# One swap in ScalarE's order in the last phase of a graph network kernel

## The chip, the cores and the metric

The kernel runs on one core of one Trainium2 chip. The metric is the device time of one execution in microseconds. Three runs of the kernel before took 1665.27, 1667.57 and 1667.99 us, median 1667.57.

The engines of a core work in parallel and each works through its own instructions in order: TensorE (PE: matmuls; PEld: its weight loads), VectorE (DVE), ScalarE (ACT), GpSimd (POOL) and SyncE (SP), which here only issues transfers. An instruction can wait for a counting semaphore that another engine raises. What stands behind a waiting instruction on the same engine waits too.

## The reference

Two layers over 50,000 nodes with 128 features and 12,500 edges, sorted by their target node. All is 32-bit floating point. Cut to what matters:

```python
x = _layernorm(x + sage_two_layers(x, src, dst, ...))

q, k, v, e = x @ Wq + bq, x @ Wk + bk, x @ Wv + bv, edge_attr @ We + be   # 4 heads x 128
kj = k[src] + e
alpha = einsum('ehd,ehd->eh', q[dst], kj) / sqrt(128)
attn = segment_softmax(alpha, dst)
msg = (v[src] + e) * attn[:, :, None]
out = segment_sum(msg, dst) + (x @ Wskip + bskip)        # 512 wide
normed = (out - mean) * rsqrt(var + 1e-5) * ln_g + ln_b
lin = normed @ Wlin + blin                               # back to 128
x = _layernorm(x + elu(lin + x))
```

## The kernel before

The kernel has five phases with a barrier behind each: set-up, the dense part over all nodes (b), the edges of the first layer (a), the preparation of edge values (c), and the attention layer over the edges (d). Only phase d matters here. It takes the last third of the time.

Phase d takes the 12,500 edges in NT = 98 tiles of 128, one tile in a turn of a software pipeline. A turn `it` works on four tiles at once: tile a = it enters (its rows are gathered, transposed, and its attention scores computed), tile b = it - 10 has its messages summed, tile c = it - 11 is normalised and multiplied by Wlin, and tile d = it - 12 gets the ELU, the second normalisation and is written out. So turns 0 to 9 have only tile a, turns 12 to 97 are full, and turns 98 to 110 have no tile a. The order of the work is written out by hand in one function for each engine (`d_pe`, `d_act`, `d_dve`, `d_pool`, `d_sync`), each a loop over `it`. `after(engine, "name", j)` makes the engine wait until the step of that name has been done for tile j, and `live(j)` says whether tile j exists. Every seventh tile ends a group; the softmax of that group is done by VectorE in three of the following turns, between L1668 and L1680.

The lines that matter, in the order of their engine within a turn:

- ScalarE: L1489 copies the transposed rows of tile a; L1494 is the exponential for the ELU of tile d, written to `d_e`; L1500 normalises the 512-wide sum of tile c from PSUM into `d_on`; L1514 makes four scaled copies of the values of tile b (`d_vex`); L1519 and L1521 turn the variance of the second normalisation of tile d into its scale; L1526 copies the transposed `d_on` of tile c for TensorE; L1540 makes the output of tile d; L1545 and L1547 turn the variance of tile b into the scale that L1500 needs in the next turn.
- VectorE: L1638 adds the linear part and x of tile d; L1642 compares targets for tile b; L1648 makes the offset `d_nm` that L1500 needs; L1654 adds the edge values of tile b; L1658 (minimum and maximum of the ELU) reads `d_e`; L1662 adds x; L1664 and L1668 are the statistics of tile d; L1680 makes the offset from the scale of L1521; L1686 stands for four dot products of tile a, each read out by a second instruction; L1692 and L1696 are the statistics of tile b.
- TensorE: L1412 transposes tile a; L1419, L1421, L1432 and L1443 are 512-wide matmuls; L1438 transposes `d_on` of tile c; L1448 sums the messages of tile b; L1454 multiplies tile c by Wlin, from what L1526 copied.
- GpSimd: L1353 gathers rows of tile a (two gathers in a turn), L1366 adds a constant row, L1370 scatters the output of tile d.

`d_e` and `d_nm` are single buffers, `d_z` has two and `d_on` four.

Of the kernel before, what the change touches and what calls it, by code (L numbers as in the profile page):

```python
# [31 lines left out]
ACT = mybir.ActivationFunctionType  # L32
# [8 lines left out]
def gnn_kernel(nc, x, src, dst, edge_attr, Ws0, Wn0, b0, Ws1, Wn1, b1, Wq, bq, Wk, bk, Wv, bv, We, be,  # L41
# [26 lines left out]
    with ExitStack() as ctx:  # L68
        def sb(name, shape, dt=F32):
            return ctx.enter_context(nc.sbuf_tensor(name, shape, dt))  # L70
# [24 lines left out]
        neg1 = sb("neg1", [P, 1])  # L95
# [24 lines left out]
        def carve(n):  # L120
            a = carve_at[0]
            carve_at[0] += n
            assert carve_at[0] <= 2 * ROWS * P
            return big[:, a:a + n]
# [56 lines left out]
        d_z = [carve(D) for _ in range(2)]  # L181
        d_e, d_t = carve(D), carve(D)
# [45 lines left out]
        def step(name):  # L228
            if name not in steps:
                steps[name] = phase_scope[0].enter_context(nc.semaphore(name))  # L230
            return steps[name]
# [693 lines left out]
        def after(eng, name, j):  # L925

            if not isinstance(j, int) or j >= 0:
                eng.wait_ge(step(name), j + 1)
# [5 lines left out]
        def landed_before(eng, s, n):  # L934

            if not isinstance(n, int) or n > 0:
                eng.wait_ge(s, n * 16)
# [333 lines left out]
        def hs(t, h):  # L1271
            return t[:, h * D:(h + 1) * D]
# [4 lines left out]
        def live(j):  # L1277

            return 0 <= j < NT

        def ends_group(j):

            return live(j) and (j % GT == GT - 1 or j == NT - 1)

        def rows_in(g):

            return H * min(GT, NT - GT * g)
# [5 lines left out]
        def saved(eng, queues, n, c):  # L1293

            if c >= 0:
                k = c % n
                eng.wait_ge(queues[k], 16 * (saves(k, c, n, NT - 1) + saves(k, c, n, 0)))
# [184 lines left out]
        def d_act(act):  # L1482
            for it in range(D_TURNS):
                a, b, c, d = it, it - LAG, it - LAG - 1, it - LAG - 2

                if live(a):
                    after(act, "d_pT", a)
                    after(act, "d_pN", a - XT)
                    act.activation(d_xT[a % XT][:, 0:2 * P], TB[:, 0:2 * P], ACT.Copy).then_inc(step("d_xT"), 1)  # L1489

                if live(d):
                    after(act, "d_z", d)
                    after(act, "d_t", d - 1)
                    act.activation(d_e, d_z[d % 2], ACT.Exp, bias=neg1[:, 0:1]).then_inc(step("d_e"), 1)  # L1494

                if live(c):
                    after(act, "d_nm", c)
                    after(act, "d_pO", c - 4)
                    saved(act, dma_co, 4, c - 4)
                    act.activation(d_on[c % 4], OB[c % 2][:], ACT.Identity, scale=scr[c % 8][:, RS:RS + 1],  # L1500
                                   bias=d_nm).then_inc(step("d_on"), 1)

                if ends_group(a - 4):
                    g = (a - 4) // GT
                    n = rows_in(g)
                    after(act, "g_pat", g)
                    act.activation(d_at[:, H * GT * g:H * GT * g + n], GB[:, 2 * P:2 * P + n], ACT.Copy).then_inc(step("g_at"), 1)

                if live(b):
                    after(act, "g_at", b // GT)  # L1510
                    after(act, "d_vs", b)
                    after(act, "d_pN", b - 1)
                    for h in range(H):
                        t = act.activation(hs(d_vex, h), hs(VB, h), ACT.Copy, scale=d_at[:, H * b + h:H * b + h + 1])  # L1514
                    t.then_inc(step("d_vex"), 1)

                if live(d):
                    after(act, "d_bn2", d)
                    act.activation(d_lw2, d_mv2[:, 1:2], ACT.Ln, bias=eps[:, 0:1]).then_inc(step("d_ln2"), 1)  # L1519
                    after(act, "d_ln2", d)  # L1520
                    act.activation(d_rs2, d_lw2, ACT.Exp, scale=-0.5).then_inc(step("d_rs2"), 1)  # L1521

                if live(c):
                    after(act, "d_pO", c)
                    after(act, "d_pY", c - 1)
                    act.activation(d_onT, OTB[:], ACT.Copy).then_inc(step("d_onT"), 1)  # L1526

                if ends_group(a - 1):
                    g = (a - 1) // GT
                    n = rows_in(g)  # L1530
                    after(act, "g_sub", g)
                    act.activation(g_ex[0:n, :], g_d[0:n, :], ACT.Exp).then_inc(step("g_ex"), 1)
                if it == NT + 7:
                    act.wait_ge(step("f_d"), 1)
                    act.activation(f_e, f_d, ACT.Exp).then_inc(step("f_e"), 1)

                if live(d):
                    after(act, "d_nm2", d)
                    landed_before(act, dma_o[d % 4], d // 4)
                    act.activation(d_out[d % 4], d_w[d % 2], ACT.Identity, scale=d_rs2,  # L1540
                                   bias=d_nm2).then_inc(step("d_o2"), 1)

                if live(b):
                    after(act, "d_bn", b)
                    act.activation(d_lw, scr[b % 8][:, VAR:VAR + 1], ACT.Ln, bias=eps[:, 0:1]).then_inc(step("d_ln"), 1)  # L1545
                    after(act, "d_ln", b)
                    act.activation(scr[b % 8][:, RS:RS + 1], d_lw, ACT.Exp, scale=-0.5).then_inc(step("d_rs"), 1)  # L1547

            act.wait_ge(step("f_sw"), 1)
            for h in range(H):  # L1550
                t = act.activation(hs(f_vT, h), hs(f_T, h), ACT.Identity, scale=f_sw[:, h:h + 1], bias=f_mw[:, h:h + 1])  # L1551
            t.then_inc(step("f_vT"), 1)
            act.wait_ge(step("f_bn"), 1)
            act.activation(f_lw, f_mv[:, 1:2], ACT.Ln, bias=eps[:, 0:1]).then_inc(step("f_ln"), 1)
            act.wait_ge(step("f_ln"), 1)
            act.activation(f_rs, f_lw, ACT.Exp, scale=-0.5).then_inc(step("f_rs"), 1)
            act.wait_ge(step("f_nm"), 1)
            act.activation(f_on, VB[:], ACT.Identity, scale=f_rs, bias=f_nm).then_inc(step("f_on"), 1)
            act.wait_ge(step("f_pO"), 1)
            act.activation(f_onT, OTB[:], ACT.Copy).then_inc(step("f_onT"), 1)  # L1560
            act.wait_ge(step("f_z"), 1)
            act.activation(f_z1, f_z, ACT.Exp, bias=neg1[:, 0:1]).then_inc(step("f_z1"), 1)
            act.wait_ge(step("f_bn2"), 1)
            act.activation(f_lw2, f_mv2[:, 1:2], ACT.Ln, bias=eps[:, 0:1]).then_inc(step("f_ln2"), 1)
            act.wait_ge(step("f_ln2"), 1)
            act.activation(f_rs2, f_lw2, ACT.Exp, scale=-0.5).then_inc(step("f_rs2"), 1)
            act.wait_ge(step("f_nm2"), 1)
            act.activation(f_out, f_sum, ACT.Identity, scale=f_rs2, bias=f_nm2).then_inc(step("f_out"), 1)
# [213 lines left out]
        phase(a_sync, a_pool, a_pe, a_act, a_dve)  # L1782
        phase(c_sync, c_pool, c_pe, c_act, c_dve)
        phase(d_sync, d_pool, d_pe, d_act, d_dve)


# [26 lines left out]
```

## Time and profile before

| | |
|---|---|
| median of three runs | 1667.57 us |
| profiled execution | 1667.57 us |
| its span | 1665.2 us |
| TensorE matmuls busy | 1498.1 us (90%) |
| weight loads | 1034.3 us (62%) |
| VectorE | 1312.2 us (79%) |
| ScalarE | 1160.1 us (70%) |
| GpSimd | 1027.2 us (62%) |
| first and last L1500 (98 in all) | 1054.0 and 1624.6 us |

The span is the time from the first to the last instruction that the hardware profiler recorded. Busy time counts only the execution of an instruction, not its waiting. On ScalarE and VectorE an instruction may begin a little before the one ahead of it has ended, so start times and not ends are what is added up. In brackets behind an instruction stands how long its engine sat idle before it, and what ended that. The granted clock is a share of TensorE's full 2.4 GHz. The 98 turns with tile c lie between 1054 and 1625 us; the chain of the last results runs behind them to the end of the span.

### The profile page before, as it was taken

To read this page: it belongs to the slowest core of one execution; us is meant where nothing else is said; L and a number is where in the kernel's file an instruction comes from. 1 tells how busy PE (TensorE), PEld (TensorE's weight loads), DVE (VectorE), ACT (ScalarE), POOL (GpSimd) and SP (SyncE) were. 2 spreads that over 40 slices of the span, in tenths; PEclk is the share of its full clock that TensorE was granted. 3 is DMA by queue.
4 is the path that set the end of the run, shared out by engine and by line. 5 is a ranking of instruction groups with operands and counts; after the bars stand their busy time and mean duration, and the time that the engine had idled before them with its cause. 6 is when DMAs were issued, how large, how long until landed. Compare 5 with 4: busy or idle time off the path is not lost. (4 is left out here: it accounts for less than half of the span.)

```text
span 1665.2 us, 34140 instructions
## 1 busy us (share of the span) xinstructions
PE 1498.1 (90%) x7749; PEld 1034.3 (62%) x7749; DVE 1312.2 (79%) x6172; ACT 1160.1 (70%) x3146; POOL 1027.2 (62%) x1038
## 2 busy tenths in 40 slices
PE   4999999999999997999688885999999999999982
PEld 3777777777777775888455542555555555555541
DVE  5999999999999997666366664788888888888861
ACT  2899999999999996444255561577777777777772
POOL 3788888868888883775355535555565555655320
PEclk9999999999999998999799998999999999999995
DMA  2566566644444442333288872333333333333210
GB/s 77 143 161 162 151 158 159 161 147 146 151 147 147 150 147 80 92 92 80 81 268 272 267 238 85 94 91 90 90 92 90 89 89 89 90 89 90 62 37 5
DMA packets 178392, 205.98 MB, mean 124 GB/s; under 512 B 36561, under 2 KB 104620, under 8 KB 178276
## 3 DMA queue, kind: packets, MB, share of 16 engines
q1 hardware_dynamic: 149656, 166.88, 33.2%
q0 software_dynamic: 27200, 36.26, 9.7%
q10 hardware_dynamic: 1420, 1.60, 0.3%
q8 instruction: 37, 0.61, 0.2%
q14 instruction: 79, 0.65, 0.2%
HBM read 106.69 MB, written 106.49 MB: 128 GB/s over the span
## 5 line engine op out<-in xcount | busy, mean ns | idle before, releaser
L1353 POOL DMA_INDIRECT big<-x_tab,look x196 | 197.8, 1009 | 91.0 <-issue 41.0
L1370 POOL DMA_INDIRECT out_dram<-big,idx x98 | 99.5, 1015 | 216.8 <-DVE big L1686 127.8
L732 PE MATMUL pb<-MG_s,big 128*128 128x256 f32 x832 | 207.3, 392 | 26.3 <-ACT big L765 26.3
L732 PEld LDWEIGHTS pb<-MG_s,big 128*128 128x128 f32 x832 | 149.6, 189 | 128.5 <-ACT big L765 112.1
L741 ACT ACTIVATE big<-big 128x128 f32<-128x128 f32 x416 | 180.3, 482 | 0.0
L715 PE MATMUL pb<-Ws1c_s,big 128*128 128x128 f32 x832 | 161.8, 276 | 0.0
L714 PE MATMUL pb<-C_s,big 128*128 128x128 f32 x832 | 161.8, 276 | 0.0
L1103 POOL DMA_INDIRECT big<-h1e_tab,hidx x98 | 97.7, 996 | 103.6 <-PE pb L982 46.6
L863 POOL TENSOR_TENSOR big<-big,cl 128x512 f32<-128x512 f32 x104 | 133.5, 1284 | 38.6 <-DVE big L837 35.9
L1454 PEld LDWEIGHTS pb<-Wg_s,big 128*128 128x128 f32 x784 | 102.1, 192 | 53.0 <-ACT big L1526 36.8
L1686 DVE CUSTOM_DVE_ANT_0 big<-pb,big,zero 128x128 f32<-128x128 f32 x392 | 113.4, 342 | 26.4 <-PE pb L1443 26.0
L905 POOL DMA_INDIRECT look<-redirect,idx x98 | 114.1, 1164 | 29.6 <-issue 27.0
L331 POOL DMA_INDIRECT a_xs<-in_x_dram,idx x98 | 100.7, 1028 | 51.0 <-issue 36.4
L877 POOL DMA_INDIRECT redirect<-idx x98 | 111.6, 1138 | 29.9 <-issue 27.4
L715 PEld LDWEIGHTS pb<-Ws1c_s,big 128*128 128x128 f32 x832 | 127.3, 193 | 0.0
L1545 ACT ACTIVATE big<-big,eps 128x1 f32<-128x1 f32 x98 | 28.9, 294 | 141.1 <-DVE big L1696 141.1
L714 PEld LDWEIGHTS pb<-C_s,big 128*128 128x128 f32 x832 | 127.1, 193 | 0.0
L787 ACT ACTIVATE big<-pb,big 128x128 f32<-128x128 f32 x416 | 118.6, 368 | 11.9
L800 DVE CUSTOM_DVE_ANT_0 big<-pb,big,zero 128x128 f32<-128x128 f32 x416 | 120.4, 345 | 1.9 <-ACTq L257 1.9
L1154 PE MATMUL pb<-We_s,a_xs 128*128 128x512 f32 x196 | 99.3, 632 | 22.9 <-ACT c_ve L1186 22.2
L837 DVE SCALAR_TENSOR_TENSOR big<-pb,big 128x128 f32<-128x128 f32 x416 | 116.4, 342 | 0.0
L1514 ACT ACTIVATE big<-pb,big 128x128 f32<-128x128 f32 x392 | 111.3, 373 | 3.3 <-DVE pb L1654 1.5
(351 smaller groups left out, 4049.6 us busy)
## 6 DMA issues: line engine op xcount, KB each, us to landing
big<-in_x_dram SPq DMA_DIRECT2D x104, 256.0 KB
x_tab<-big SPq DMA_DIRECT2D x98, 256.0 KB
out_dram<-big SPq DMA_DIRECT2D x98, 256.0 KB, 2.1
ve_tab<-c_ve SPq DMA_DIRECT2D x98, 256.0 KB, 3.1
c_ve<-ve_tab SPq DMA_DIRECT2D x98, 256.0 KB, 2.8
h1e_tab<-a_rows SPq DMA_DIRECT2D x25, 256.0 KB, 2.6
x_tab<-a_rows SPq DMA_DIRECT2D x25, 256.0 KB, 2.4
big<-eT_tab SPq DMA_DIRECT2D x98, 64.0 KB, 1.9
```

Source lines behind the costliest of these rows:

```text
L714: pe.matmul(o, b_xT[(u - 1) % 2][:, r * P:(r + 1) * P], C_s[:], start=True, stop=False)
L715: t = pe.matmul(o, b_h1T[:, r * P:(r + 1) * P], Ws1c_s[:], start=False, stop=True)
L732: t = pe.matmul(o, b_x1T[:, r * P:(r + 1) * P], MG_s[:], start=True, stop=True)
L741: return act.activation(b_o[u % 2][:, r * D:(r + 1) * D], b_w[u % 2][:, r * D:(r + 1) * D], ACT.Identity, scale=brs3[:, r:r + 1], bias=b_n ...
L787: t = act.activation(b_x1[(u - 1) % 4][:, r * D:(r + 1) * D], PY[(u - 1) % 2][:, r * D:(r + 1) * D], ACT.Copy, bias=1.0, scale=brs1[:, r:r ...
L800: t = v.tensor_tensor_reduce(b_junk[:, r * D:(r + 1) * D], PMG[(u - 3) % 2][r // 2][:, (r % 2) * 256 + 128:(r % 2) * 256 + 256], b_x1[(u - ...
L837: t = v.scalar_tensor_tensor(out=b_z[(u - 3) % 2][:, r * D:(r + 1) * D], in0=PMG[(u - 3) % 2][r // 2][:, (r % 2) * 256:(r % 2) * 256 + 128 ...
L863: g.tensor_tensor(b_x1c[u % 2].rearrange("p (r d) -> p r d", r=R), b_x1[(u - 2) % 4].rearrange("p (r d) -> p r d", r=R), cl[:].rearrange(" ...
L877: g.indirect_dma_start(out=redirect, out_offset=bass.IndirectOffsetOnAxis(ap=where, axis=0), in_=rows, in_offset=None, bounds_check=N - 1, ...
L905: g.indirect_dma_start(out=look[:, 0, e:e + 1], out_offset=None, in_=redirect, in_offset=bass.IndirectOffsetOnAxis(ap=idx[:, SRC, e:e + 1] ...
L1353: g.indirect_dma_start(out=o, out_offset=None, in_=x1_tab, in_offset=bass.IndirectOffsetOnAxis(ap=look[:, a, j:j + 1], axis=0), bounds_che ...
L1686: t = v.tensor_tensor_reduce(hs(d_junk, h), hs(PB, h), d_x1d[a % XD], SCALE, zero[:, 0:1], ALU.mult, ALU.add, d_al[:, H * a + h:H * a + h ...
```

## The change

In the ScalarE function of phase d the block for tile c (the normalisation that writes `d_on`) and the block for tile d (the exponential that writes `d_e`) trade places. Nothing else is changed: the waits, the buffers and the other engines' orders are the same.

```diff
                     act.activation(d_xT[a % XT][:, 0:2 * P], TB[:, 0:2 * P], ACT.Copy).then_inc(step("d_xT"), 1)
 
-                if live(d):
-                    after(act, "d_z", d)
-                    after(act, "d_t", d - 1)
-                    act.activation(d_e, d_z[d % 2], ACT.Exp, bias=neg1[:, 0:1]).then_inc(step("d_e"), 1)
-
                 if live(c):
                     after(act, "d_nm", c)
                     after(act, "d_pO", c - 4)
                     saved(act, dma_co, 4, c - 4)
                     act.activation(d_on[c % 4], OB[c % 2][:], ACT.Identity, scale=scr[c % 8][:, RS:RS + 1],
                                    bias=d_nm).then_inc(step("d_on"), 1)
+
+                if live(d):
+                    after(act, "d_z", d)
+                    after(act, "d_t", d - 1)
+                    act.activation(d_e, d_z[d % 2], ACT.Exp, bias=neg1[:, 0:1]).then_inc(step("d_e"), 1)
 
                 if ends_group(a - 4):
```

On ScalarE, one ordinary turn of phase d of the kernel before, from the copy of the transposed rows to the last scale:

```order
L1489 ACTIVATE big<-pb 128x256
L1494 ACTIVATE big<-big,neg 128x128
L1500 ACTIVATE big<-pb,big 128x512
L1514 ACTIVATE big<-pb,big 128x128 x4
L1519 ACTIVATE big<-big,eps 128x1
L1521 ACTIVATE big<-big 128x1
L1526 ACTIVATE big<-pb 128x512
L1540 ACTIVATE big<-big 128x128
L1545 ACTIVATE big<-big,eps 128x1
L1547 ACTIVATE big<-big 128x1
```

The same turn in the changed kernel, where the swap shifts two line numbers: L1495 is the normalisation (L1500 before) and L1501 the exponential (L1494 before):

```order
L1489 ACTIVATE big<-pb 128x256
L1495 ACTIVATE big<-pb,big 128x512
L1501 ACTIVATE big<-big,neg 128x128
L1514 ACTIVATE big<-pb,big 128x128 x4
L1519 ACTIVATE big<-big,eps 128x1
L1521 ACTIVATE big<-big 128x1
L1526 ACTIVATE big<-pb 128x512
L1540 ACTIVATE big<-big 128x128
L1545 ACTIVATE big<-big,eps 128x1
L1547 ACTIVATE big<-big 128x1
```

The exponential has moved behind the normalisation, and both stay ahead of the four scaled copies. The orders of the other engines are the same in both kernels.

## Rows read from the trace of the kernel before

**Rows 1.** Stretches: start:end, length, PE, PEld, DVE, ACT, POOL busy, clock, DMA share, GB/s

```profile
1128.00:1560.00 432.00, 432.00 (x1781) 249.80 (x1780) 348.63 (x1484) 307.38 (x971) 251.87 (x288) 1.00 0.33 89
1560.00:1600.00 40.00, 34.55 (x139) 17.98 (x139) 29.41 (x100) 29.35 (x89) 11.24 (x16) 1.00 0.21 59
```

**Rows 2.** Timeline of ScalarE, one turn: start us, duration us, instruction, [idle before <-releaser]

```profile
1300.93 0.29 ACT L1545 ACTIVATE big<-big,eps 128x1 f32<-128x1 f32 x1 [1.50 <-DVE big L1696]
...
1301.63 0.39 ACT L1494 ACTIVATE big<-big,neg 128x128 f32<-128x128 f32 x1
1301.92 0.77 ACT L1500 ACTIVATE big<-pb,big 128x512 f32<-128x512 f32 x1
1302.58 1.14 ACT L1514 ACTIVATE big<-pb,big 128x128 f32<-128x128 f32 x4
1303.75 0.29 ACT L1519 ACTIVATE big<-big,eps 128x1 f32<-128x1 f32 x1
1304.08 0.20 ACT L1521 ACTIVATE big<-big 128x1 f32<-128x1 f32 x1
1304.19 0.58 ACT L1526 ACTIVATE big<-pb 128x512 f32<-128x512 f32 x1
```

**Rows 3.** Timeline of VectorE, the same turn

```profile
1300.71 0.18 DVE L1696 BATCH_NORM_AGGREGATE big<-big 128x2 f32<-128x6 f32 x1
...
1301.49 0.16 DVE L1648 SCALAR_TENSOR_TENSOR big<-big 128x1 f32<-128x1 f32 x1
1301.62 0.70 DVE L1654 TENSOR_TENSOR pb<-pb,c_ve 128x512 f32<-128x512 f32 x1
1302.23 0.28 DVE L1658 SCALAR_TENSOR_TENSOR big<-big 128x128 f32<-128x128 f32 x1
1302.55 0.29 DVE L1662 TENSOR_TENSOR big<-big 128x128 f32<-128x128 f32 x1
...
1303.53 0.18 DVE L1668 BATCH_NORM_AGGREGATE big<-big 128x2 f32<-128x6 f32 x1 [0.37 <-DVE big L1664]
1304.31 0.16 DVE L1680 SCALAR_TENSOR_TENSOR big<-big 128x1 f32<-128x1 f32 x1 [0.60 <-ACT big L1521]
1304.64 0.35 DVE L1686 CUSTOM_DVE_ANT_0 big<-pb,big,zero 128x128 f32<-128x128 f32 x1 [0.17 <-PE pb L1443]
...
1306.56 0.18 DVE L1696 BATCH_NORM_AGGREGATE big<-big 128x2 f32<-128x6 f32 x1
```

**Rows 4.** Waits, 1128 to 1560 us: who waited for whom, total us, times, longest us

```profile
DVE big L1686 <- PE pb L1443: 4.0, 24, 0.2
```

**Rows 5.** Timeline, the last exponential and its reader

```profile
1629.50 0.40 ACT L1494 ACTIVATE big<-big,neg 128x128 f32<-128x128 f32 x1 [1.83 <-DVE big L1638]
1629.93 0.29 DVE L1658 SCALAR_TENSOR_TENSOR big<-big 128x128 f32<-128x128 f32 x1 [0.47 <-ACT big L1494]
```

**Rows 6.** Timeline of VectorE, a turn with group work

```profile
1318.24 0.18 DVE L1696 BATCH_NORM_AGGREGATE big<-big 128x2 f32<-128x6 f32 x1
...
1322.33 0.14 DVE L1680 SCALAR_TENSOR_TENSOR big<-big 128x1 f32<-128x1 f32 x1
1322.40 0.33 DVE L1686 CUSTOM_DVE_ANT_0 big<-pb,big,zero 128x128 f32<-128x128 f32 x1
...
1324.29 0.18 DVE L1696 BATCH_NORM_AGGREGATE big<-big 128x2 f32<-128x6 f32 x1
```

**Rows 7.** Timeline of TensorE, the product with Wlin in the turn of rows 2

```profile
1305.29 1.05 PE L1454 MATMUL pb<-Wg_s,big 128*128 128x128 f32 x8
```

**Rows 8.** Timeline of ScalarE, L1500 for tiles 0, 86 and 97

```profile
1053.98 0.78 ACT L1500 ACTIVATE big<-pb,big 128x512 f32<-128x512 f32 x1
...
1561.74 0.77 ACT L1500 ACTIVATE big<-pb,big 128x512 f32<-128x512 f32 x1
...
1624.62 0.76 ACT L1500 ACTIVATE big<-pb,big 128x512 f32<-128x512 f32 x1
```

**Rows 9.** Timeline of GpSimd, the two gathers in the turn of rows 2

```profile
1301.57 1.02 POOL L1353 DMA_INDIRECT big<-x_tab,look  x1 [0.30 <-DVE big L1638]
1302.90 1.00 POOL L1353 DMA_INDIRECT big<-x_tab,look  x1 [0.31 <-issue]
```

## The prediction

> **What bounds the kernel now.** I read the change first, because it touches one loop only: the last phase, where ScalarE runs nine or ten instructions a turn. So everything outside about 1030 to 1633 us of the span stays as it is. Then I asked for the busy time of each engine in two stretches [rows 1]. In the stretch 1128 to 1560, TensorE is busy 432.00 of 432 us at the full granted clock (2.4 GHz), VectorE 348.6 and ScalarE 307.4. That makes TensorE the bound, with matmuls back to back. In the stretch behind it, where no new tiles enter, TensorE has gaps (34.55 of 40). The question is how far behind TensorE the next limit is, and busy shares don't tell that. So I went through one turn instruction by instruction on ScalarE [rows 2] and VectorE [rows 3], to find where these two wait for each other.
>
> They form a ring. VectorE's L1696 (variance of tile b) ends; ScalarE makes the scale from it (L1545 and its successor); in the next turn VectorE makes the offset (L1648, 1301.49), then L1654 and L1658 (the ELU's minimum, 1302.23), L1662, L1664, L1668 (1303.53); ScalarE answers with L1519 and L1521; VectorE goes on with L1680 (1304.31), four dot products (L1686), L1692 and again L1696 (1306.56). From L1696 to L1696 that is 5.85 us. The only place in it where VectorE waits for somebody outside the ring is L1686, which sits 0.17 us idle for TensorE [rows 3]. In the stretch 1128 to 1560, some 73 turns, there are only 24 such waits, 4.0 us in all [rows 4]. So the ring is nearly as slow as TensorE, about 5.67 us against 5.84, and in two turns of three it has no slack at all. The other idle times of VectorE, 0.37 us before L1668 and 0.60 before L1680, are round trips inside the ring, and move with it. They are no cover.
>
> **The change, part by part.** No instruction is added or removed. ScalarE does the normalisation of tile c (L1500, 0.77 us) before the exponential of tile d (L1494, 0.39 us) instead of after it.
>
> *Normalisation earlier.* It needs L1648, which starts at 1301.49 and takes 0.16 us; ScalarE's answers to VectorE start 0.03 to 0.04 us after the end they wait for (L1668 ends at 1303.71, L1519 starts at 1303.75) [rows 2, 3]. So it starts at about 1301.70 instead of 1301.92, 0.22 us earlier. Its reader on TensorE is the transpose L1438, which stands behind other matmuls on a fully busy engine: worth nothing while TensorE has no gap.
>
> *Exponential later.* The instruction behind L1500 starts 0.66 us after it (1301.92 to 1302.58) [rows 2], so the exponential starts at 1302.36 instead of 1301.63, 0.73 us later, and ends at about 1302.75. Its reader, L1658, starts at the end of its wait with 0.03 us more (at 1629.50 the exponential took 0.40 us and L1658 started at 1629.93) [rows 5], so at about 1302.79. In the old order it started at 1302.23, held only by L1654 ahead of it. VectorE works in order, so L1662, L1664, L1668 and all behind them move by the same 0.56 us.
>
> *The four scaled copies (L1514)* come 0.29 us behind the exponential as they came behind the normalisation: 1302.65 instead of 1302.58. ScalarE is done with them at about 1303.8, before the late L1668 lets it go on at about 1304.3. The 1.50 us in which ScalarE idled before L1545 [rows 2] hides none of this: the idle time lies behind the delay, not ahead of it.
>
> *What the stall that goes leaves.* The ring grows by 0.56 us and loses the wait for TensorE. From L1680 to L1686 is 0.33 us with that wait [rows 3] and 0.07 without it (1322.33 to 1322.40) [rows 6]; I take back 0.22, between the 0.17 shown as idle and that difference of 0.26. Net +0.34 us in an ordinary turn: 6.18 instead of 5.84. TensorE now gets its gap: the copy L1526 ends at about 1305.33 instead of 1304.77, and L1454, which ran from 1305.29 [rows 7], starts 0.1 to 0.4 us late.
>
> *Turns with group work.* In three turns of seven VectorE does the softmax of a group (two scans and a subtraction, two scans, or a reciprocal and copies) between L1668 and L1680. There L1686 waits for nobody, and L1696 to L1696 takes 6.05 us (1318.24 to 1324.29) [rows 6]; the ring alone sets such a turn, so it pays all of the 0.56.
>
> *Sum.* A mean turn gains (4 x 0.34 + 3 x 0.56)/7 = 0.43 us. From tile c = 0 (1053.98) to c = 86 (1561.74) are 86 turns of 5.90 us [rows 8]: 86 x 0.43 = 37.3 us. I add 1 us for the group scans, which slide into the time of GpSimd's addition. In the last 11 turns, 1561.74 to 1624.62 [rows 8], TensorE has gaps. There either VectorE's chain is pushed by 0.56 or the copies L1514 by the 0.30 that the exponential now costs in front of them, and one or two turns wait for other things: 11 x 0.4 = 4.4 us. The closing chain behind 1633 is untouched. Total 43 us. The profiled execution took 1667.57 us, which is also the median of the runs shown, its span 1665.2: 1667.6 + 43 = 1710.6 us.
>
> *Bounds.* Below: if VectorE recovers 0.26 and the group turns cost only as much as ordinary ones, 0.30 x 86 + 11 x 0.2 = 28 us, 1696. Above: 0.56 in each of 97 turns is 54 us, 1722. A gain is excluded while the ring is as close to TensorE as rows 3 show.
>
> The trace shows L1658 beginning at 1302.23 inside GpSimd's gather of 1301.57 to 1302.59 and taking 0.28 us, so that gather doesn't hold it up [rows 3, 9]. The Trainium skill ("SBUF — State Buffer", SBUF: two separate sides) says that VectorE's instructions with two SBUF inputs and a GpSimd instruction that reads SBUF share a pair of ports, and the one that issues second is blocked until the other is done. The trace does not agree for this gather; if the rule held for the second gather, the third rival below would be the outcome.
>
> **The rivals.**
> 1. *Nothing changes (1667.6).* The delay would vanish in idle time: VectorE is 19% idle and ScalarE 29% [rows 1], and TensorE is busy all the time. Against it: of VectorE's idle time in a turn only 0.17 us is a wait for an engine outside the ring. It would need L1658 to be ready less than 0.2 us late, and the two durations alone make it 0.56. The Trainium skill ("Perfetto Trace Analysis", Identifying the Most-Contended Engine) ranks engines by occupancy, TensorE by its weight loads and not by matmul time. By that VectorE (81%) is ahead of the weight loads (58%), which warns against taking the 100% for cover.
> 2. *Faster.* If TensorE really waited for the normalisation at L1438 each turn, 0.22 us earlier would give up to 0.22 x 97 = 21 us, 1646. For it: the normalisation is the last thing L1438 needs. Against: 432.00 of 432 us busy. It decides from the point where the exponential costs VectorE less than the ring's 0.17 us of slack.
> 3. *Blocked by a gather.* The late L1662 would start at about 1303.11, just inside GpSimd's second gather (1302.90 to 1303.90) [rows 9]; in the old order it started at 1302.55, in the end of the first. If that gather held it to its end, it would end at 1303.9 instead of 1303.4: another 0.5 x 86 = 43 us, 1754. Against it: L1658, also with two SBUF inputs, took its ordinary 0.28 us in a gather.
> 4. *TensorE adds its own restart.* If each gap of TensorE cost it the 0.3 us on top that a weight load after a wait may take, and this fed back into the ring, a turn would grow by 0.43 + 0.3: 1740. Against: TensorE's own 5.84 us leave 0.34 us of room in a 6.18 us turn. Its granted clock stayed at the full level in 1560 to 1600 with more idle time than this would bring [rows 1], so I expect no drop there.
>
> **How the numbers follow.** Forecast (1696 to 1723) 0.82; rival 1: 0.07; rival 2: 0.03; rival 3: 0.03; rival 4: 0.05. Under 0.2% (3.3 us) a change can't be told from none: the three runs lie 0.16% apart. Faster 0.03, same 0.07, slower 0.90. The range leaves out the rivals.
>
> **What would show it.** After the change the full turns should be about 6.3 us on average. VectorE's L1658 should have a wait of some 0.5 us for the exponential in each turn; L1686's wait for TensorE should be gone; TensorE should be busy about 93% in that stretch instead of 100%, with its waits at L1454 for the copy L1526. ScalarE's wait for L1668 should appear before L1519. If L1658 doesn't wait, or waits and the turn stays 5.9 us, the ring was not what I took it for. If the turn is 6.7 us or more, look at L1662's duration first, then at TensorE's gaps.

## The result, and the profile after

| | before | after |
|---|---|---|
| median | 1667.01 us (4 runs) | 1707.70 us (4 runs) |
| ratio | | 1.0245, 95% interval 1.0227 to 1.0263 |
| profiled execution | 1667.57 us | 1708.48 us |
| its span | 1665.2 us | 1706.6 us |

The swap makes the kernel 40.7 us slower. By the instruction L1696, which ends VectorE's work on tile b, the place can be told exactly. The row of tile 0 and the row of tile 86 stand first for the kernel before, then for the changed one (timeline of VectorE: start us, duration us, instruction, [idle before <-releaser]):

```profile
1053.01 0.18 DVE L1696 BATCH_NORM_AGGREGATE big<-big 128x2 f32<-128x6 f32 x1
...
1560.53 0.18 DVE L1696 BATCH_NORM_AGGREGATE big<-big 128x2 f32<-128x6 f32 x1
```

```profile
1052.62 0.18 DVE L1696 BATCH_NORM_AGGREGATE big<-big 128x2 f32<-128x6 f32 x1
...
1596.61 0.18 DVE L1696 BATCH_NORM_AGGREGATE big<-big 128x2 f32<-128x6 f32 x1
```

The 86 turns between them took 507.52 us (5.901 each) and take 543.99 (6.325 each): 36.5 us. The next 11 turns took 62.3 us and take 66.7: 4.4 us. The rest of the span is 0.6 us longer in all.

One ordinary turn of ScalarE after the change, to set beside [rows 2]:

```profile
1318.96 0.78 ACT L1495 ACTIVATE big<-pb,big 128x512 f32<-128x512 f32 x1
1319.63 0.39 ACT L1501 ACTIVATE big<-big,neg 128x128 f32<-128x128 f32 x1
1319.92 1.13 ACT L1514 ACTIVATE big<-pb,big 128x128 f32<-128x128 f32 x4
1321.58 0.29 ACT L1519 ACTIVATE big<-big,eps 128x1 f32<-128x1 f32 x1 [0.53 <-DVE big L1668]
```

The same turn of VectorE, beside [rows 3]:

```profile
1317.98 0.18 DVE L1696 BATCH_NORM_AGGREGATE big<-big 128x2 f32<-128x6 f32 x1
...
1318.76 0.16 DVE L1648 SCALAR_TENSOR_TENSOR big<-big 128x1 f32<-128x1 f32 x1
1318.84 0.70 DVE L1654 TENSOR_TENSOR pb<-pb,c_ve 128x512 f32<-128x512 f32 x1
1320.06 0.29 DVE L1658 SCALAR_TENSOR_TENSOR big<-big 128x128 f32<-128x128 f32 x1 [0.51 <-ACT big L1501]
1320.38 0.29 DVE L1662 TENSOR_TENSOR big<-big 128x128 f32<-128x128 f32 x1
...
1322.14 0.16 DVE L1680 SCALAR_TENSOR_TENSOR big<-big 128x1 f32<-128x1 f32 x1 [0.60 <-ACT big L1521]
1322.22 0.35 DVE L1686 CUSTOM_DVE_ANT_0 big<-pb,big,zero 128x128 f32<-128x128 f32 x1
...
1324.13 0.18 DVE L1696 BATCH_NORM_AGGREGATE big<-big 128x2 f32<-128x6 f32 x1
```

There is a wait that was not there before: L1658 idles 0.51 us for the exponential. It starts 2.08 us behind L1696, where it started 1.52 behind it. The 0.17 us that L1686 waited for TensorE is gone, and L1696 follows L1696 after 6.15 us. The waits of the stretch 1128 to 1560 say the same in total (who <- whom: total us, times, longest us):

```profile
PEld pb L1454 <- ACT big L1526: 65.5, 68, 1.5
DVE big L1658 <- ACT big L1501: 34.6, 68, 0.7
ACT big L1519 <- DVE big L1668: 33.9, 68, 0.9
```

All 68 turns of the stretch have all three waits, and the list no longer holds L1686 waiting for TensorE [rows 4]. The first of these lines is TensorE's largest wait and looks like the cause. It is the weight load of L1454 waiting for ScalarE's late copy. Whether it is, the first experiment asks.

### The profile page after: what moved, and what is told of

Its sections match the earlier page's. It is cut to its first block and busy times, and to the rows that moved or that the text cites. A ratio compares the mean times of both kernels' runs of the same rounds, so it can differ in the third digit from the quotient of the medians.

```text
span 1706.6 us, 34140 instructions
## 1 busy us (share of the span) xinstructions
PE 1520.9 (89%) x7749; PEld 1023.4 (60%) x7749; DVE 1315.2 (77%) x6172; ACT 1168.3 (68%) x3146; POOL 1029.6 (60%) x1038
## 5 line engine op out<-in xcount | busy, mean ns | idle before, releaser
L1370 POOL DMA_INDIRECT out_dram<-big,idx x98 | 99.6, 1016 | 256.9 <-DVE big L1686 122.9
L1454 PEld LDWEIGHTS pb<-Wg_s,big 128*128 128x128 f32 x784 | 95.8, 192 | 97.5 <-ACT big L1526 97.1
L1454 PE MATMUL pb<-Wg_s,big 128*128 128x128 f32 x784 | 114.2, 289 | 18.3 <-ACT big L1526 15.3
L1686 DVE CUSTOM_DVE_ANT_0 big<-pb,big,zero 128x128 f32<-128x128 f32 x392 | 113.2, 342 | 20.9 <-PE pb L1443 20.9
L787 ACT ACTIVATE big<-pb,big 128x128 f32<-128x128 f32 x416 | 118.9, 368 | 11.9
```

What stands on the lines that cost most here:

```text
L787: t = act.activation(b_x1[(u - 1) % 4][:, r * D:(r + 1) * D], PY[(u - 1) % 2][:, r * D:(r + 1) * D], ACT.Copy, bias=1.0, scale=brs1[:, r:r ...
L1454: t = pe.matmul(LY, hs(d_onT, h), Wg_s[:, h, :], start=(h == 0), stop=(h == H - 1))
L1686: t = v.tensor_tensor_reduce(hs(d_junk, h), hs(PB, h), d_x1d[a % XD], SCALE, zero[:, 0:1], ALU.mult, ALU.add, d_al[:, H * a + h:H * a + h ...
```

## The experiments

Two theories stood against each other. The *ring theory*: VectorE and ScalarE wait for each other in a ring, the swap puts 0.56 us into it, and what TensorE does no longer matters. Its rival: TensorE is still the bound, and pays for its input at L1454 coming late. Line numbers in the texts are those of the kernel before, unless a row shows another.

### The copy for TensorE moved early, swap kept

```diff
+                if live(c):
+                    after(act, "d_pO", c)
+                    after(act, "d_pY", c - 1)
+                    act.activation(d_onT, OTB[:], ACT.Copy).then_inc(step("d_onT"), 1)
                 if live(d):
                     after(act, "d_bn2", d)
...
-                if live(c):
-                    after(act, "d_pO", c)
-                    after(act, "d_pY", c - 1)
-                    act.activation(d_onT, OTB[:], ACT.Copy).then_inc(step("d_onT"), 1)
```

> The swapped kernel, with ScalarE's copy of the transposed tile c (L1526 of before) moved ahead of the logarithm and exponential of the second normalisation, into the 0.53 us in which ScalarE waits for L1668. Ring theory (the full turns are set by the ring VectorE - ScalarE - VectorE): TensorE's wait for the copy before L1454 shrinks or goes, full turns stay 6.15 us (ordinary), total 1705 to 1711 us. Rival (TensorE's waits at L1454, 0.3 us a turn, are what costs): 0.3 x 86 = 26 us come back, about 1682 us.

Measured 1703.5 us (ratio 1.0225 to before, 1.0208 to 1.0242). The waits of this kernel in the same stretch (L1520 is the copy here):

```profile
PEld pb L1432 <- ACT big L1489: 63.7, 68, 1.5
PEld pb L1454 <- ACT big L1520: 15.3, 64, 0.2
DVE big L1658 <- ACT big L1501: 34.6, 68, 0.7
```

The weight load's wait fell from 65.5 to 15.3 us, and the 86 full turns kept their length (544.7 us against 544.0). TensorE's idle time has only moved: it now waits 63.7 us at L1432, where it waited 25.2. The total came out 1.5 us below the expected range; the last 11 turns take 63.7 us instead of 66.7, and what follows them 1.5 us less. TensorE's largest wait cost nothing in the full turns.

### TensorE given less work, with and without the swap

```diff
-                    pe.matmul(OB[b % 2][:], X(b, 1), Wskip_s[:], start=True, stop=False)
...
-                    pe.matmul(OB[b % 2][:], d_same[b % 2], d_vex, start=False, stop=True)
+                    pe.matmul(OB[b % 2][:], d_same[b % 2], d_vex, start=True, stop=True)
```

With the swap:

> The swapped kernel without the matmul with Wskip (L1421, 0.86 us of TensorE per turn; the skip term of the output is left out). Ring theory: TensorE is not the bound any more, so full turns stay 6.15 us and only the last 11 turns may gain; 1699 to 1708 us. If TensorE still sets the turns: up to 0.86 x 97 = 83 us less, 1625 us.

Measured 1709.4 us. VectorE's statistics of tiles 0 and 86 (L1695 here):

```profile
1053.21 0.18 DVE L1695 BATCH_NORM_AGGREGATE big<-big 128x2 f32<-128x6 f32 x1
...
1597.18 0.18 DVE L1695 BATCH_NORM_AGGREGATE big<-big 128x2 f32<-128x6 f32 x1
```

The full turns take 543.97 us, where they take 543.99 with the matmul. Taking 0.86 us of work a turn from TensorE changes nothing in them: in the swapped kernel TensorE is not their bound. The last 11 turns grew from 66.7 to 68.6 us instead of gaining, which puts the total above the expected range; why they grew was not followed.

Without the swap:

> The kernel before without the matmul with Wskip (the skip term of the output is left out). Ring theory: the ordinary turns fall from TensorE's 5.84 us only to the ring's 5.67 (0.17 us x 4 of 7 turns x 86 = 8 us), the turns with group work don't move; total 1655 to 1661 us. If TensorE alone bounds with plenty of room behind it: 0.86 us a turn, 1584 us.

Measured 1660.3 us (0.9968, 0.9957 to 0.9980). The same two rows, and the busy times of the stretch (columns as in [rows 1]):

```profile
1050.95 0.18 DVE L1695 BATCH_NORM_AGGREGATE big<-big 128x2 f32<-128x6 f32 x1
...
1551.02 0.18 DVE L1695 BATCH_NORM_AGGREGATE big<-big 128x2 f32<-128x6 f32 x1
```

```profile
1128.00:1560.00 432.00, 396.29 (x1651) 211.04 (x1649) 351.70 (x1499) 311.58 (x987) 253.53 (x292) 1.00 0.32 89
```

The full turns take 500.07 us, 5.815 each. Of 0.86 us a turn the kernel before gives back 0.087. TensorE is now busy 396.29 of 432 us and VectorE no longer waits for it anywhere in the stretch, so 5.815 us is what the ring itself needed: behind TensorE there was almost no room.

These two runs give the swap's cost without TensorE's cover: 543.97 - 500.07 = 43.9 us, 0.51 us a turn. Of it 507.52 - 500.07 = 7.45 us were slack, and 36.5 us show.

### The instruction ahead of the exponential made shorter

```diff
-                    act.activation(d_on[c % 4], OB[c % 2][:], ...
+                    act.activation(d_on[c % 4][:, 0:2 * D], OB[c % 2][:, 0:2 * D], ...
```

> The swapped kernel with only the first 256 of the 512 columns normalised (the other half of d_on is left out). Ring theory: the exponential and L1658 come about 0.38 us earlier, ordinary turns fall to TensorE's 5.84 us, turns with group work by 0.38: (4 x 0.31 + 3 x 0.38)/7 x 86 = 29 us, and 4 in the last turns; total 1670 to 1680 us. If the length of the instruction ahead of the exponential doesn't matter: 1708 us.

> The kernel before with only the first 256 of the 512 columns normalised (the other half of d_on is left out). The normalisation is not in the ring there, so full turns don't move; only the last turns may gain. 1662 to 1667 us. If ScalarE's work counts as such, it would gain as much as in the swapped kernel, about 30 us.

Measured 1687.7 us with the swap (1.0129, 1.0114 to 1.0145), above the expected range, and 1666.5 without (1.0001, 0.9992 to 1.0010), as expected. Timeline of the swapped one in an ordinary turn:

```profile
1333.19 0.56 ACT L1495 ACTIVATE big<-pb,big 128x256 f32<-128x256 f32 x1
1333.65 0.39 ACT L1501 ACTIVATE big<-big,neg 128x128 f32<-128x128 f32 x1
...
1334.08 0.29 DVE L1658 SCALAR_TENSOR_TENSOR big<-big 128x128 f32<-128x128 f32 x1 [0.30 <-ACT big L1501]
```

The direction held on both sides, the size did not. I had counted on 0.38 us, but half the columns take 0.56 us and not half of 0.77, so the exponential starts 0.46 us behind the normalisation instead of 0.67. That is 0.21 us, and the wait of L1658 fell from 0.51 to 0.30, the ordinary turn from 6.15 to 5.94 us. The 0.21 us taken away in front of the exponential came out of the ordinary turn whole with the swap. Without it, the full turns kept their length: 507.50 us against 507.52.

### The round trip filled, swap kept

```diff
-                if live(d):
-                    after(v, "d_rs2", d)
-                    after(v, "d_o2", d - 1)
-                    v.scalar_tensor_tensor(out=d_nm2, in0=d_mv2[:, 0:1], scalar=-1.0, in1=d_rs2, ...
                 if live(a):
                     after(v, "d_pP", a)
...
                     t.then_inc(step("d_al"), 1)
+                if live(d):
+                    after(v, "d_rs2", d)
+                    after(v, "d_o2", d - 1)
+                    v.scalar_tensor_tensor(out=d_nm2, in0=d_mv2[:, 0:1], scalar=-1.0, in1=d_rs2, ...
```

> The swapped kernel, with VectorE's offset L1680 (which waits 0.60 us for ScalarE's scale) moved behind the four dot products L1686. Ring theory: the dot products fill that round trip, the ring of an ordinary turn shortens from 6.15 to about 5.5 us, below TensorE's 5.84; turns with group work stay near 6.6, and the late copy before L1454 may hold TensorE at about 6.0 us a turn. Total 1670 to 1690 us although the swap is still there, nearest 1680. If the cost of the swap lay elsewhere (ports, TensorE's gaps), 1705 us or more.

Measured 1698.1 us (1.0193, 1.0176 to 1.0210): 9.6 us of the 40.7 come back, fewer than the 20 to 40 expected. Ordinary turns were 5.53, 6.42, 5.83 and 6.11 us in a row, mean 5.97, as expected (about 6.0); but the three turns with group work took 6.56, 6.27 and 6.87 us. My total of 1680 had taken 6.0 us for a mean over both kinds, which was an error in the sum: (4 x 5.97 + 3 x 6.57)/7 is 6.23, and 6.223 was measured.

> The swapped kernel with both moves: the offset behind the dot products and the copy for TensorE ahead of the logarithm. Ring theory: with the copy early nothing holds TensorE at L1454, so it comes closer to the kernel before than with the late offset alone: 1665 to 1678 us, and at least 3 us below that one. If the late copy plays no part: the same as with the late offset alone.

Measured 1685.3 us (1.0114, 1.0098 to 1.0129), 12.8 us below the one move. In the same place of the trace the ordinary turns are now 5.52, 6.03, 5.84 and 5.84 us, while those with group work stay at 6.56, 6.28 and 6.88. So the late copy, which cost the full turns nothing while the ring was slower, costs them once the ring is shortened: two moves worth 4 and 10 us alone are worth 22 together. In the 86 full turns alone they are worth -0.7 and 8.8 us, and 16.4 together. My absolute figure, built on the same faulty mean, was too low.

### The same moves without the swap

> The kernel before, with VectorE's offset L1680 moved behind the four dot products L1686. Ring theory: the ring of ordinary turns falls to about 5.0 us and of turns with group work stays about 6.0, their mean is below TensorE's 5.84, so TensorE sets all full turns: 5.90 to 5.84 is 5 us; total 1658 to 1666 us. Rival: the later output instruction L1540 and scatter push something else, 1670 us or more.

Measured 1665.3 us (0.9993, 0.9984 to 1.0002): no difference. Here the waits are the lesson. L1680 is the first dot product in this kernel, and its wait for TensorE in the stretch 1128 to 1560 is

```profile
DVE big L1680 <- PE pb L1443: 32.8, 39, 0.9
```

against 4.0 us in 24 waits [rows 4]. VectorE waits eight times as long for TensorE, and still the 86 full turns take 507.35 us instead of 507.52. The 5 us that I had expected did not come, because the mean of 5.90 us was TensorE's and not the ring's: where a turn with group work runs over on VectorE, the one behind it is short (6.27 and 5.74 us here), and the sum stays.

TensorE's own rows show where its 5.90 comes from. In both kernels, from L1419 to L1419, five of its turns in seven take 5.84 us. One takes 5.95, with an extra transpose (L1428) of 0.11 us. One takes 6.17, with another (L1406). This is the end of that turn and of the next in the kernel before:

```profile
1334.62 1.05 PE L1454 MATMUL pb<-Wg_s,big 128*128 128x128 f32 x8
1335.60 0.24 PE L1406 MATMUL pb<-ident,big 28*128 28x28 f32 x1
1335.78 0.44 PE L1412 MATMUL pb<-ident,big 128*128 128x128 f32 x2
1336.05 1.02 PE L1419 MATMUL pb<-Wv_s,big 128*128 128x512 f32 x2
...
1340.79 1.05 PE L1454 MATMUL pb<-Wg_s,big 128*128 128x128 f32 x8
1341.68 0.38 PE L1412 MATMUL pb<-ident,big 128*128 128x128 f32 x2
1341.89 1.02 PE L1419 MATMUL pb<-Wv_s,big 128*128 128x512 f32 x2
```

From L1454 to L1419 are 1.43 us with L1406 and 1.10 without it. (5 x 5.84 + 5.95 + 6.17)/7 is 5.90: TensorE's extra transposes for a group make up the whole difference between 5.84 and 5.90.

One move makes the limit of the argument clear, the early copy alone:

> The kernel before with only ScalarE's copy for TensorE (L1526) ahead of the logarithm L1519. In the swapped kernel this was free, since ScalarE waited 0.53 us for L1668 there. Here ScalarE has no such wait, so the ring theory says the scale comes 0.50 us later: ordinary turns grow by 0.50 less the 0.17 us of slack and 0.06, about 0.27 us to 6.11; turns with group work keep 5.97 to 6.05, as VectorE is busy with the group until the scale is there. 49 x 0.27 = 13 us, 1678 to 1682 us. If ScalarE's order in itself mattered little beside a busy TensorE: 1663 to 1667 us.

Measured 1674.5 us (1.0052, 1.0035 to 1.0069). The same edit that took 4 us off the swapped kernel costs the unswapped one 9 us, mostly in ordinary turns, as expected. The size missed: three of the four grew from 5.84 to 5.93 us and not to 6.11, since the logarithm came about 0.3 us later and not 0.50. The fourth, behind the reciprocal turn, grew from 5.79 to 6.15 us and gives nearly half of the loss: there ScalarE has one more copy ahead of the logarithm (L1507, 0.19 us).

Three more, to find out if the moves give a kernel faster than both, and what the swap costs with all of them:

> The kernel before with the offset L1680 behind the dot products, and also the two small copies of a group's edge values (L1624, L1625) behind them. With the late offset alone every turn with a reciprocal took 6.27 us, because the first copy lasted 0.53 us instead of 0.09 beside GpSimd's gather. If that copy is what held such turns: they fall to about 5.9 us, 12 x 0.4 = 5 us, total 1658 to 1662 us. If TensorE's late start in those turns is the reason: no change from the late offset alone, 1665 us.

> The same, and ScalarE's copy for TensorE ahead of the logarithm, without the swap. In the swapped kernel the early copy left the full turns alone and took 2.9 us off the last 11 turns. The same is expected here, as the offset behind the dot products has room for a later scale: 1655 to 1660 us, 2 to 3 us below the version without it. If the later logarithm lengthens the ring: 1662 us or more.

> The swapped kernel with all three moves. If the ring theory holds, what is left of the swap's cost are the turns with group work, in which VectorE has no idle time but for the exponential (0.52 us): 12 reciprocal turns shorter by 0.3 to 0.4 us than with the two moves (1685 us), total 1679 to 1683 us, so the swap still costs about 22 us against the same moves without it.

Measured 1665.2 us (0.9996, 0.9987 to 1.0005), 1663.3 us (0.9982, 0.9973 to 0.9991) and 1687.0 us (1.0128, 1.0112 to 1.0143). The two small copies were not what held the reciprocal turns: these still take 6.26 us, and the turn behind them 5.75, because VectorE catches up and TensorE sets the sum. In the second, the full turns stay at 507.46 us, and the last 11 take 60.3 us instead of 62.1. That makes it the fastest version of this study that leaves nothing out, 0.18% below the kernel before. The third lies 4 us above the expected range and 1.7 us above the version with two moves. It takes 23.7 us more than the second: with the slack that these moves make, the swap keeps more than half of its price.

## Why the prediction was right, and where it missed

*The exponential 0.73 us later, L1658 0.56 us later.* Measured: the exponential starts 1.65 us behind L1696 instead of 0.92, and L1658 2.08 us instead of 1.52: 0.73 and 0.56. The normalisation starts 0.23 us earlier. The half-width runs show that it is the delay and its size that count, and that an earlier end of the normalisation is worth nothing.

*Ordinary turns 6.18 us.* 6.15 measured. The gap from L1680 to L1686 is 0.08 us, so 0.25 us came back and not 0.22.

*Turns with group work: the ring alone sets them, each pays 0.56.* This step failed, in its reason and a little in its size. The three kinds went from 6.05, 5.97 and 5.98 us to 6.56, 6.41 and 6.61. The late-offset run without the swap shows that the kernel before was set by TensorE over these turns too. The prediction took TensorE for 5.84 us in every turn and read "in two turns of three it has no slack at all"; TensorE's own mean was 5.90, and the ring lent and borrowed around it. So the slack was not 0.22 us in four turns of seven, 0.13 a turn, but 0.087. The price ahead of the slack was not 0.56 us in every turn but 0.51 in the mean. The mean of my sum, 0.43 us, is close to the measured 0.424 = 0.51 - 0.087 because these two errors cancel; that is luck. The right working is that difference, and VectorE's waits in the trace of before don't give it: they show 4.0 us in 73 turns, and the slack was 7.45 us in 86. It took a run with TensorE's work taken away to show the ring's own mean.

*Plus 1 us for the group scans.* Wrong sign. In the kernel before the second scan lay beside GpSimd's addition:

```profile
1327.64 0.46 POOL L1366 TENSOR_TENSOR big<-big,cl 128x128 f32<-128x128 f32 x1
1327.72 0.67 DVE L1616 TENSOR_TENSOR_SCAN big<-big 28x128 f32<-28x128 f32 x1
```

After the change the addition falls on the first scan, which takes 0.60 us instead of 0.53, and the second takes 0.41:

```profile
1302.15 0.47 POOL L1366 TENSOR_TENSOR big<-big,cl 128x128 f32<-128x128 f32 x1
...
1302.30 0.60 DVE L1613 TENSOR_TENSOR_SCAN big<-big 28x128 f32<-28x128 f32 x1
...
1302.94 0.41 DVE L1616 TENSOR_TENSOR_SCAN big<-big 28x128 f32<-28x128 f32 x1
```

Over twelve groups all the scans together take 21.79 us instead of 24.54, so they gave back 2.75 us and added none. In the two runs without the Wskip matmul they take 21.78 us with the swap and 25.95 without it: 4.17 us over 86 turns, 0.05 a turn. By this estimate they account for the difference between 0.56 and 0.51.

*The last 11 turns: 4.4 us.* 4.4 measured. I took this as a middle between two prices and did not test which of them holds in which turn.

*Total.* 43 us forecast, from terms of 37.3, 1 and 4.4. The spans of the two profiles show 36.5 for the 86 turns with the scans in it, 4.4 for the last 11 and 0.6 for the rest, 41.5 together. Between the profiled executions it is 40.9, between the medians 40.7.

*Rival 1, nothing changes,* fell with the waits of L1658. Its cover existed, 7.45 us over the full turns, and it was used up. *Rival 2, faster,* fell with the half-width run without the swap, which ended the normalisation 0.2 us earlier and gained nothing. *Rival 3, blocked by a gather:* L1662 takes 0.29 us at 1320.38, just inside the gather of 1320.30 to 1321.30:

```profile
1320.30 1.00 POOL L1353 DMA_INDIRECT big<-x_tab,look  x1 [0.31 <-issue]
```

So no gather held it there, nor in 76 of the 77 turns in which it starts inside one. In the one other turn it lasted 0.60 us and ended just ahead of the gather:

```profile
1231.10 1.00 POOL L1353 DMA_INDIRECT big<-x_tab,look  x1 [0.31 <-issue]
...
1231.46 0.60 DVE L1662 TENSOR_TENSOR big<-big 128x128 f32<-128x128 f32 x1
```

So such a hold-up did come once; it made L1662 0.3 us longer.

*Rival 4, TensorE's restart,* fell with the run without the Wskip matmul: with more idle time on TensorE the full turns stayed as they were. Its price was too high as well. After its wait the product with Wlin takes 1.16 us, 0.11 more than in [rows 7]:

```profile
1322.65 1.16 PE L1454 MATMUL pb<-Wg_s,big 128*128 128x128 f32 x8
```

The granted clock stayed at 1.00.

*TensorE busy about 93%.* It shows 97.8% (stretch 1128 to 1560, beside [rows 1]):

```profile
1128.00:1560.00 432.00, 422.30 (x1655) 224.58 (x1654) 325.91 (x1380) 293.60 (x908) 240.94 (x273) 1.00 0.30 83
```

The reason is how the number is made, not the kernel. Slices of consecutive matmuls overlap in the trace (1.02 us long, 0.86 us apart), so a gap shows only when it is longer than the overlap. The count of matmuls tells it better: 1655 instead of 1781 in the same 432 us, 7% fewer. The Trainium skill ("Perfetto Trace Analysis", Identifying the Most-Contended Engine) warns that matmul busy time misjudges TensorE and prefers MFU (the share of the peak matmul rate that is used) and the weight loads' busy time. The trace agrees in direction: weight loads fell from 249.8 to 224.6 us, 10%, where matmul time fell by 2%.

## What to carry to other kernels

A saturated engine says who sets the time, not how close the next limit is. Follow one turn through the engines that answer each other, and look for the waits in it that are for an outsider. Idle times inside the ring are no cover. The outsider's waits say that slack exists, not how much: here they showed 4.0 us in 73 turns, and 7.45 us in 86 were found. Average both over whole groups of turns, and if the size matters, take work away from the saturated engine and measure.

In this kernel an instruction of 0.4 us that another engine reads next belonged ahead of a longer one with a later reader. The price of the wrong order was the time by which the reader came late (0.56 us) in each turn, less the slack. TensorE's largest wait cost nothing until the ring ahead of it was shortened, and one move gained in one order and lost in the other, so moves must be tried together.

## What the runs showed of the hardware

Two things I had not expected. Half of the columns of a 128x512 ScalarE instruction that reads PSUM still take 0.56 of 0.78 us, so cutting its width is worth less than in proportion. And a tiny copy on VectorE was held up beside a gather of GpSimd, where 128x128 instructions with two inputs were not, but for the one above. In the version with the late offset and no swap, the 28x2 copy lasted 0.53 to 0.54 us instead of 0.09 in 11 turns of 14, and ended just ahead of the gather:

```profile
1331.32 1.00 POOL L1353 DMA_INDIRECT big<-x_tab,look  x1 [0.31 <-issue]
...
1331.75 0.53 DVE L1624 COPY big<-big 28x2 f32<-28x2 f32 x1
```

Beside a scatter (L1370) L1642 lasted 0.75 to 0.76 us instead of 0.28 in five of the last turns of the kernel before. What decides which instruction is held was not tried.
